# Four conditioned layers on eight cores: order of copies, of one transposition and of loads around attention

### What is the reference?

```python
# A
h = x * (scale * rsqrt(mean(x * x) + EPS))
val, gate = split(h @ up_w.T)
x = act_quant(val * gelu(gate)) @ weight_quant(down_w).T + x
# B
x = x + a_alpha * attention(ada_rmsnorm(x))
# C
h = ada_rmsnorm(x)
x = x + f_alpha * (silu(h @ gate_w.T) * (h @ hidden_w.T) @ out_w.T + out_b)
# D
x = layernorm(x) * l2_w ** 2 + shift(cond)
Wd_b = Wd + 0.1 * (cond @ Wdd.T + bdd)      # one matrix per sequence
Wu_b = Wu + 0.1 * (cond @ Wdu.T + bdu)
x = x + relu(x @ Wd_b.T + bd) @ Wu_b.T + bu
```

### Which lines change?

In attention the turned probabilities of sequence b-1 are copied ahead of the exponential of sequence b at every step (it was so at b = 3 alone). Behind attention the first turned norm of C (`c_turn(0)`) goes ahead of the last turning of probabilities on TensorE, and `norm_high(0)` ahead of the table load for silu and of a copy on ScalarE. Feed-forward loads 1 and 2 are issued later, among the chunks, and the first two stores with them. Of stage C's last product the low part is made by VectorE instead of GpSimd, with a semaphore of its own. In stage A, one gelu and one copy change places with their neighbours.

```diff
@@ sync
                 load_hyper(3)
                 load_ffn(0)
                 load_hyper(4)
+                load_hyper(5)
+                store_chunks(0)
                 load_ffn(1)
-                load_hyper(5)
+                load_hyper(6)
+                load_hyper(7)
+                store_chunks(1)
                 load_ffn(2)
-                store_chunks(0)
-                for i in range(1, 6):
+                for i in range(2, 6):
                     load_hyper(2 * i + 4)
                     load_hyper(2 * i + 5)
                     store_chunks(i)
@@ gpsimd
                 for m in range(FC):
-                    act_low(FC + m)
+                    if m < FC - 1:
+                        act_low(FC + m)
@@ scalar
                 gelu_of(0, 0)
+                gelu_of(1, 0)
                 up_high(2, 0)
                 up_high(2, 1)
-                gelu_of(1, 0)
...
                 quants(1)
+                quants_out(0)
                 hyper_out(0)
-                quants_out(0)
...
                     if b == 7:
                         squares_b(0)
-                    if b == 3:
-                        turned_out(2)
+                    if b >= 1:
+                        turned_out(b - 1)
                     exponent(b)
                     if b == 0:
                         values_out(0)
                         act.wait_ge(a_resid_done, 4)
                         squares(3, sq_made)
-                    if b >= 1 and b != 3:
-                        turned_out(b - 1)
...
                 turned_out(7)
+                norm_high(0)
                 act.activation(warm[:, 0:1], ones_bd[:, 0:1], ACT.Silu)
                 hyper_out(12)
-                norm_high(0)
@@ vector
+                last = BLOCKS * FC - 1
+                dve.wait_ge(act_hi_made, last + 1)
+                dve.tensor_tensor(act_lo[:, last % FC], act_f[:, last % 2], act_hi[:, last % FC].bitcast(F32), ALU.subtract).then_inc(act_lo_last, 1)
                 c_scale(1)
@@ tensor
-                    pe.wait_ge(act_lo_made, M + 1)
+                    if M < BLOCKS * FC - 1:
+                        pe.wait_ge(act_lo_made, M + 1)
+                    else:
+                        pe.wait_ge(act_lo_last, 1)
...
+                c_turn(0)
                 turn_probs(7)
                 attend(6)
                 hyper(12)
-                c_turn(0)
                 attend(7)
```

More of the change, by code:

```diff
@@ L250, in build @@
             sem("c_" + n) for n in ("up_done", "silu_done", "prod_done", "act_hi_made", "act_lo_made", "y_done"))
+        act_lo_last = sem("c_act_lo_last")
         c_yt_made, c_y_turned, c_resid_done = sem("c_yt_made"), sem("c_y_turned"), sem("c_resid_done")
```

### What does the profiler show before the change?

One profiled execution on the slowest core, in us unless ns is written; L12 is line 12 of the kernel. 1 busy time (PEld: TensorE's weight loads), 2 busy tenths in 40 slices (PEclk: granted clock), 3 DMA queues, 4 the chain that ended last, 5 costly groups with the idle time before them and its releaser, 6 DMA issues.

```text
span 147.2 us, 3024 instructions; the slowest of 8 cores (142.0 to 147.2 us)
## 1 busy us (share of the span) xinstructions
PE 131.2 (89%) x1168; PEld 96.4 (65%) x1168; DVE 81.2 (55%) x172; ACT 81.4 (55%) x165; POOL 53.2 (36%) x67
## 2 busy tenths in 40 slices
PE   6979799989989898799999883999999989996872
PEld 2446558667556765377556453887979989995651
DVE  0155975798792358444395718371647495742620
ACT  4185674983479978585995491352343333332442
POOL 3042985000200001593387200123242369988200
PEclk9999999999999999999999997799999999999999
DMA  4899999999999999999999997030022890000012
GB/s 117 181 264 300 180 327 372 318 337 331 287 283 329 347 324 361 307 352 318 366 311 331 329 325 292 0 53 18 4 37 38 266 304 7 0 0 0 18 58 73
DMA packets 9071, 31.16 MB, mean 212 GB/s; under 512 B 1312, under 2 KB 4128, under 8 KB 6368
## 3 DMA queue, kind: packets, MB, share of 16 engines
q1 hardware_dynamic: 8768, 30.44, 66.2%
q10 hardware_dynamic: 288, 0.52, 1.4%
HBM read 28.34 MB, written 2.62 MB: 210 GB/s over the span
## 4 chain that ended last, share of the span: by engine, by line
PE 53%; DMA 22%; DVE 7%; ACT 6%; SPq 5%; issue 4%; POOL 1%; POOLq 1%; DVEq 0%; ACTq 0%
DMA ring<-w_hyper 12%; DMA condw_in<-cond_w 10%; PE bank_h L1081 7%; PE bank_pair L74 5%; PE bank_pair L76 4%; PE bank_pair L75 4%; PE bank_g L1196 2%; PE bank_p L74 2%; PE bank_p L75 2%; PE bank_p L76 2%; PE bank_p L1158 2%; PE bank_pair L1148 2%; PE bank_o L76 2%; PE bank_o L74 2%; PE bank_o L75 2%
## 5 line engine op out<-in xcount | busy, mean ns | idle before, releaser
L440 POOL TENSOR_TENSOR act_lo<-act_f,act_hi 128x256 fp32r<-128x256 f32 x16 | 11.8, 738 | 28.1 <-ACT act_hi L668 28.1
L1081 PE MATMUL bank_h<-ring,small 128*32 128x512 f32 x128 | 17.0, 601 | 1.1 <-DMA ring<-w_hyper 1.1
L432 POOL TENSOR_TENSOR wc_lo<-wc_raw,wc_hi 128x1024 fp32r<-128x1024 f32 x6 | 14.1, 2365 | 10.4 <-ACT wc_hi L524 5.5
L385 POOL TENSOR_SCALAR mean_sq<-sumsq 128x2 f32<-128x2 f32 x6 | 1.2, 194 | 33.2 <-ACT xn L473 32.7
L74 PE MATMUL bank_pair<-h_hi,wc_hi 128*128 128x256 f32 x32 | 10.0, 311 | 2.5 <-ACT h_hi L528 2.3
L668 ACT ACTIVATE act_hi<-act_f 128x256 fp32r<-128x256 f32 x16 | 6.7, 418 | 8.9 <-DVE act_f L938 8.9
L870 DVE TENSOR_REDUCE s_max<-bank_pair 128x8 f32<-128x512 f32 x8 | 5.5, 689 | 10.2 <-PE bank_pair L1148 10.2
L75 PE MATMUL bank_pair<-h_lo,wc_hi 128*128 128x256 f32 x32 | 9.5, 296 | 0.0
L659 ACT ACTIVATE silu<-bank_pair 128x256 f32<-128x256 f32 x8 | 3.1, 382 | 11.6 <-PE bank_pair L76 11.6
L76 PE MATMUL bank_pair<-h_hi,wc_lo 128*128 128x256 f32 x32 | 9.4, 295 | 0.0
L74 PE MATMUL bank_p<-h_hi,wc_hi 128*128 128x256 f32 x32 | 9.3, 291 | 0.0
(11 more groups left out here) (208 smaller groups left out, 388.1 us busy)
## 6 DMA issues: line engine op xcount, KB each, us to landing
ring<-w_hyper SPq DMA_DIRECT2D x16, 1024.0 KB, 13.9
wc_raw<-w_ffn SPq DMA_DIRECT2D x3, 1024.0 KB, 16.3
ring<-w_up SPq DMA_DIRECT2D x3, 512.0 KB, 10.9
ring<-w_down SPq DMA_DIRECT2D x1, 1024.0 KB, 16.5
wb<-w_attn SPq DMA_DIRECT2D x1, 1024.0 KB, 20.7
adapter_weights<-hy_out SPq DMA_DIRECT2D x16, 64.0 KB, 11.1
adapter_weights<-hy_more SPq DMA_DIRECT2D x16, 64.0 KB, 3.2
wd<-adapter_weights SPq DMA_DIRECT2D x2, 512.0 KB, 6.1
```

Source lines behind the costliest of these rows:

```text
L432: pool.tensor_tensor(wc_lo[:, i, cols], wc_raw[:, i, cols], wc_hi[:, i, cols].bitcast(F32), ALU.subtract).then_inc(ffn_lo_made, 1)
L440: pool.tensor_tensor(act_lo[:, m], act_f[:, m % 2], act_hi[:, m].bitcast(F32), ALU.subtract).then_inc(act_lo_made, 1)
L1081: ins = pe.matmul(bank_h[32 * j:32 * (j + 1), :], cond2[:, :], slot_of(HYPER_PIECE[k])[:, j * 512:(j + 1) * 512], start=True, stop=True)
```

### How fast was the old version?

| | |
|---|---|
| time, median of 3 runs | 150.08 us (149.51 to 150.23) |
| profiled execution, its own time | 149.02 us |
| span of its slowest core (all: 142.0 to 147.2) | 147.2 us |
| TensorE busy | 131.2 us (89%) |
| VectorE busy | 81.2 us (55%) |
| ScalarE busy | 81.4 us (55%) |
| GpSimd busy | 53.2 us (36%) |
| chain that ended last | TensorE 53%, DMA 22%, VectorE 7%, ScalarE 6% |

### What happened to the run time?

The edit saved 3.9% of the run time.

After the change the kernel takes 144.32 us (median of 4 runs, 144.02 to 145.64), against 150.16 us for the kernel before in runs made beside it (149.51 to 151.21). The ratio is 0.961, with a 95% interval of 0.952 to 0.970. The profiled execution took 144.02 us, its slowest core spans 142.2 us; before these were 149.02 and 147.2.

What follows compares the result with a forecast made beforehand. TensorE was taken to bound the kernel through attention and feed-forward, so only its few waits could be won. 1.1 + 2.5 + 1.4 + 0.35 = 5.35 us, less some new waits, gave 145.2 us, range 143.7 to 147.6.

Steps and rivals of the forecast that it cites:

- deduction for new waits: Whole kernel: some of the summed 5.35 us gain would be lost to new waits, so 145.2 us was forecast.
- The pause: Before layer C's feed-forward: TensorE stood idle 2.35 us; turning and rounding earlier should start it some 2.5 us sooner.
- The clock: First sixteen or so feed-forward products: without idling before them, 0.12 us apiece instead of 0.21, another 1.4 us.
- The load: Adapter chunk 6: TensorE's 1.09 us wait should go, with only feed-forward load 1 ahead in the queue; 1.1 us.
- The last subtraction: Last low part, moved to VectorE: TensorE had waited 0.76 us for GpSimd; saves 0.35 us.
- The copies: Attention: copying probabilities earlier was, with the gelu change, worth at most a few tenths, counted as nothing.
- The other gelu order: Stage A: the changed gelu order was, with earlier probability copies, worth at most a few tenths, counted as nothing.

### Why the prediction held, and where its terms were off

The forecast was 145.2 us, in a range of 143.7 to 147.6, and a gain of 5.35 us before a deduction for new waits. Measured were 144.32 us and a ratio of 0.961 (0.952 to 0.970). The main cause is the way into the feed-forward of layer C. The normalised tiles are now turned before the last attention products, and their rounding on ScalarE goes ahead of a table load and a copy. TensorE no longer pauses 2.35 us there (0.6 us at most after the change), and in the profiled execution the clock no longer falls behind it. With these two put back alone the kernel took 147.5 us, 0.983 of before: over half of the gain was lost.

*The pause, forecast at 2.5 us.* From adapter chunk 11 to the feed-forward TensorE took 7.79 us before and 5.06 after. With the turn and the rounding both put back it took 7.24 us, so these two together give 2.18 us, a little under the forecast. The remaining 0.55 us is put down to copying the turned probabilities ahead of the next exponential, since in that run TensorE waited 0.55 us before the last turning of probabilities instead of 1.13; no run put the copies back alone. The prediction gave all of it to turn and rounding and nothing to the copies: the size was right, the shares were not. With the rounding alone put back the stretch took 6.53 us: the early turn by itself gives 0.71 us, and the early rounding another 1.47. These are no prices of their own. With both put back the rounding waited 0.90 us for VectorE, with ScalarE already free, so an early rounding would have gained nothing without the early turn.

*The clock, forecast at 1.4 us.* Behind the pause the first products took 0.21 us each instead of 0.12, and six of eight cores needed 4.25 to 4.52 us to chunk 13 instead of 2.90 to 3.00; the other two kept the clock through the same pause. That is 1.5 us, all of it won in the profiled execution. Five unread products put into the pause of the kernel before gave the same 2.90 to 3.00 us on every core at no cost in time ahead of them, so the pause was the cause. Why two cores kept the clock through the same pause is open. Nor is the clock safe on every core: in one of the four executions of the kernel after, the longest (145.64 us), two cores show 0.988 again; it was not profiled. On the slowest core the granted clock was 0.50 from 90.71 to 93.84 us, while these products took 0.21 us, and 0.99 in the 3 us behind, when they took 0.12: the levels of 1.2 and 2.4 GHz. The Trainium skill (TensorE: Matmul & The Clock Gate, What's actually happening) has the half-rate level follow on idleness; the traces agree in the direction, and show that pauses of 2.05 and 2.35 us are enough on most cores here.

*The load, forecast at 1.1 us.* The stretch from the first scores to the second block's keys fell by 1.42 us on the slowest core. Of that 0.26 us is put down to the copies, as cores without a wait show (10.64 against 10.38 us), and 1.16 us to the wait for chunk 6. Before, cores waited from nothing to this much, which makes the term one of the slowest core rather than of the kernel. With the old order of loads alone put back the kernel took 144.87 and 146.34 us, 0.970 of before instead of 0.961, with intervals that overlap; that the order costs this microsecond rests on the traces.

*The last subtraction, forecast at 0.35 us.* This term failed: the prediction priced the subtraction by "VectorE took 0.69 us for such a subtraction twice as wide", and did not ask what GpSimd would do meanwhile. On VectorE it took 0.91 us for half that width, and TensorE waited 0.90 us instead of 0.76. Taking the subtraction from GpSimd let GpSimd go on at once to two sums of weights, the first of 1.28 us; VectorE, starting in the middle of it, ended 0.29 us behind it. With the sums held back until the subtraction was done it took 0.43 us, and the way from the last product to TensorE was 0.35 us shorter than before, the amount forecast. The Trainium skill (SBUF — State Buffer, Who interferes with whom) says that a VectorE instruction with two inputs in SBUF contends with a GpSimd instruction that reads SBUF, because its second input comes through a read interface that the two engines share. The times agree with that: both engines lost by the overlap, as the subtraction ended 0.29 us behind the first sum and the second sum took 1.47 instead of 1.28 us. That it is this interface and no other part is not shown by a run here.

*The copies, counted as nothing.* They gave some 0.55 + 0.26 = 0.8 us, inside the stretches that the prediction put down to the turn and to the load. The other gelu order shows no gain: the first scores of attention start at 49.3 us on average after and 49.1 before.

The sum of 5.35 us stands against 5.13 us between the two traces and 5.84 us between the medians, and the deduction for new waits was hardly needed. That the sum came so close is in part luck: 0.8 us of copies that it had left out stood against 0.3 us too much for turn and rounding, and against a subtraction that lost 0.13 us where 0.35 us were to be saved.

### What carries over to other kernels?

Here a pause of some 2 us of the matrix engine between two stages cost its length and, on most cores, 1.5 us more at half clock behind it; so look at the clock row behind every gap, and fill or close the gap by bringing forward the whole chain that feeds the next stage, on every engine, not the first link alone: the early turn without the early rounding gave 0.71 of 2.18 us. When an instruction is moved to another engine, ask what the first engine does with the time it gets: it may start work that gets in the way of the one moved. And on many cores, read a wait on all of them: one that differs from core to core counts only where it falls on the slowest.

### What did the runs show that was not expected?

The clock fell behind the same pause of 2.35 us on six cores of eight and not on the other two, and behind 2.05 us on seven of eight. Five matrix products whose result is dropped, put into that pause, kept the clock up on all eight cores of the profiled execution; the time came to 0.987 of before, with an interval of 0.972 to 1.0015 that includes no gain. A float32 product of 256 columns took two records of 0.21 us at full clock, not one; taking a merged row of eight records (1.99 us) for eight products, where it is four, had halved the price expected for it. And one GpSimd sum beside it doubled the time of a VectorE subtraction, 0.43 to 0.91 us.
